# A two-layer graph network with expert passes: the last pass scattered straight into the output, a shorter router, and one turn taken a step sooner

### Which function is being tuned?

```python
x = x + L0_gnn(layernorm(x), ...)
x = x + L0_ffn(layernorm(x))     # top 2 of 8 experts, softmax over the two chosen logits
x = x + L1_gnn(layernorm(x), ...)
x = x + L1_ffn(layernorm(x))     # softmax over 8 logits, then the top 2 with their probabilities

# the expert part of layer 1 (layer 0 has a gate and another activation)
probs = softmax(xf @ Wr.T + br)
top2_prob, top2_idx = top_k(probs, 2)
comb = zeros((n, e)).at[arange(n)[:, None], top2_idx].add(top2_prob)
h = gelu(einsum('nd,edh->enh', xf, W1) + b1[:, None, :])
o = einsum('enh,ehd->end', h, W2) + b2[:, None, :]
y = einsum('ne,end->nd', comb, o)
```

### What was edited?

- Layer 1's running x is kept in the output tensor itself, which gets 257 rows more (769; rows 1 to 512 are returned). The last pass of layer 1 is weighed into `y_last`, half on ScalarE and half on VectorE, and added by one more indirect transfer (`send_last`) after the penultimate pass's transfers (`send_rows`). The read back, the one-hot products, the adds and the store of layer 1 are gone; layer 0 keeps them.
- In the last planned pass of both layers the penultimate pass is transposed at step 3 instead of 4 and weighed at step 4 instead of 5.
- The router picks the two experts straight from the logits; the exponentials and shares are computed after the masks (`weights`). The filler matmuls (`keep_busy`) go from 11 to 2 and from 15 to 6. The mask counts places from 1, with one operation less; the slot rows of the first pass follow its gather in another PSUM bank.
- In layer 0 the branch on further passes is taken at step 5 of the last planned pass, with the planned end as the other arm; in layer 1 it stays behind step 7.

```diff
@@ layer 1 kept in the output
-        x_dram = [nc.dram_tensor(f"x_dram{f}", [N + 1 + 2 * P, D], F32, kind="Internal").ap() for f in range(2)]
+        x_dram = [nc.dram_tensor("x_dram0", [N + 1 + 2 * P, D], F32, kind="Internal").ap(), out]
...
+        FORK = 5
...
+                self.branch_at = FORK if f == 0 else J
@@ SyncE, end of layer 1
-            for t in range(T):
-                sp.wait_ge(x_added, T + t + 1)
-                sp.dma_start(out[t * P:(t + 1) * P, :], x_sb[:, t, :]).then_inc(out_done, 16)
-            sp.wait_ge(out_done, 16 * T)
+            sp.wait_ge(x_kept[1], ex[1].x_store)
@@ GpSimd
+            def send_last(rows, tiles):
+                pool.wait_ge(last_weighed, 2)
+                for s, n in tiles:
+                    pool.indirect_dma_start(out, bass.IndirectOffsetOnAxis(ap=rows[0:n, s:s + 1], axis=0),
+                                            y_last[0:n, s, :], None, compute_op=ALU.add).then_inc(last_sent, 16)
+                pool.wait_ge(last_sent, 16 * len(tiles))
...
+                    rows_of(1, x.base - 1)
+                    n = count_more(1, pool)
+                    with pool.If(n < 1):
+                        send_rows(1, x.base - 2)
+                        send_last(rows_i[:, x.base - 1, :], x.tiles(x.base - 1))
@@ ScalarE and VectorE, last planned pass
-                if j == (5 if x.final(e) else 6) and not first:
+                if j == (4 if x.final(e) else 6) and not first:
                     weigh(x, e - 1)
@@ ScalarE, finish (VectorE has the like for the other half)
+                    if f == 1:
+                        act.wait_ge(x.slots_ready, last + 1)
+                        s, m, a, b, y = back_parts(x, last)[0]
+                        nc.scalar.activation(y_last[0:m, s, a:b], pb[y][0:m, a:b], ACT.Identity,
+                                             scale=at_slot(last, s, m)).then_inc(last_weighed, 1)
+                        return
@@ TensorE, step
-                if j == (4 if x.final(e) else 5) and not first:
+                if j == (3 if x.final(e) else 5) and not first:
                     turn_out(x, e - 1)
@@ VectorE, choose
-                if f == 0:
-                    V.tensor_tensor(rsum[:, :], top[:, :, 1], top[:, :, 0], ALU.subtract).then_inc(rt_logit, 1)
-                    dve.wait_ge(rt_exp, 1)
...
-                ch.link(V.tensor_tensor(pick[:, :, :, :], pick[:, :, :, :],
-                                        bc(tw[:, :, :].rearrange("p t r -> p r t"), 3, NE), ALU.mult))
-                ch.link(V.tensor_tensor(comb[:, :, :], pick[:, 0, :, :], pick[:, 1, :, :], ALU.add))
-
-                V.tensor_scalar(chosen[:, :, :], comb[:, :, :], 0.0, None, ALU.not_equal).then_inc(comb_ready, 1)
+                V.tensor_tensor(chosen[:, :, :], pick[:, 0, :, :], pick[:, 1, :, :], ALU.add).then_inc(comb_ready, 1)
                 dve.wait_ge(comb_ready, f + 1)
+
+            def weights(f):
+                dve.wait_ge(rt_exp, f + 1)
+                new = combp[:, :, 0:NE]
+                if f == 0:
+                    ch.link(V.tensor_tensor(new, logit[:, :, :], chosen[:, :, :], ALU.mult))
+                    ch.link(V.tensor_reduce(rsum[:, :], new, AX_X, ALU.add))
...
@@ VectorE, places
-                node_lo(f, 1, 3)
+                V.tensor_tensor(logit[:, :, :], logit[:, :, :], bc(top[:, :, 0], 2, NE), ALU.subtract).then_inc(rt_logit, 1)
+                node_lo(f, 1, 2)
                 dve.wait_ge(place_psum, f + 1)
...
-                ch.link(V.scalar_tensor_tensor(place[:, :, :], counts, 1.0, chosen[:, :, :], ALU.add, ALU.mult))
-                ch.link(V.tensor_scalar(placep[:, :, 0:NE], place[:, :, :], 1.0, None, ALU.subtract))
+                ch.link(V.scalar_tensor_tensor(placep[:, :, 0:NE], counts, 1.0, chosen[:, :, :], ALU.add, ALU.mult))
                 to_slots(ex[f], 0)
-                ch.link(V.tensor_copy(combp[:, :, 0:NE], comb[:, :, :]))
+                node_lo(f, 2, T)
+                weights(f)
                 split_shares(0, NE, ch)
                 to_aux(ex[f], 0)
-                node_lo(f, 3, T)
@@ VectorE, layer 1 ahead of choose
-            for t in range(T):
-                ch.link(V.tensor_reduce(rmax[:, t:t + 1], logit[:, t, :], AX_X, ALU.max))
-            V.tensor_tensor(logit[:, :, :], logit[:, :, :], bc(rmax[:, :], 2, NE), ALU.subtract).then_inc(rt_logit, 1)
-            dve.wait_ge(rt_exp, 2)
...
             choose(1)
             places(1)
             experts(1)
-            for t in range(T):
-                add_back(1, t)
@@ TensorE
-            keep_busy(1, 11)
+            keep_busy(1, 2)
             positions(0)
...
-            keep_busy(1, 15)
+            keep_busy(1, 6)
             positions(1)
```

More of the change, by code:

```diff
@@ L276, in build_network @@
         back_share = sb("back_share", [P, 2], F32)
+        last_slots = sb("last_slots", [P, 2], F32)
+        last_i = sb("last_i", [P, 2], U32)
         spare_i = sb("spare_i", [P, 2], I32)
@@ L362, in build_network @@
         back_psum = sem("back_psum")
+        last_weighed = sem("last_weighed")
+        last_sent = sem("last_sent")
         x_added = sem("x_added")
@@ L558, in bc, with slot_bank @@
             return u.to_broadcast(shape)
-        def slot_bank(s, n):
-            return pb[7][0:n, 504 + 4 * s:508 + 4 * s]
+        def slot_bank(s, n, first=False):
+            return pb[4 if first else 7][0:n, 504 + 4 * s:508 + 4 * s]
         def at_slot(p, s, n):
@@ L683, in more_experts @@
                 with sp.If(n < 1):
-                    sp.wait_ge(x.y_free, x.base)
-                    reload()
                     if f == 0:
+                        sp.wait_ge(x.y_free, x.base)
+                        reload()
                         next_matrices(x.chunks)
@@ L693, in more_experts @@
                     further(sp, x, n, body)
-                    last = n + (x.base - 1)
-                    sp.wait_ge(x.y_free, last + 1)
-                    reload()
                     if f == 0:
+                        last = n + (x.base - 1)
+                        sp.wait_ge(x.y_free, last + 1)
+                        reload()
                         next_matrices(last * J + (J + AHEAD))
@@ L816, in send_back, with send_rows @@
                 pool.wait_ge(x.rows_ready, 4 * e + 4)
+            def send_rows(f, e):
+                x = ex[f]
                 pool.wait_ge(x.y_act, e + 1)
@@ L825, in send_back, with last_rows_of @@
                 nc.gpsimd.memset(settled[:, f, 1 + e:2 + e], 0.0).then_inc(x.y_free, 1)
+            def last_rows_of():
+                pool.wait_ge(back_tab, 3)
+                nc.gpsimd.tensor_scalar(vacant[:, :], last_slots[:, :], 0.0, None, ALU.is_equal).then_inc(rank_step, 1)
+                pool.wait_ge(rank_step, 6 + 2 * NE + 1)
+                nc.gpsimd.tensor_tensor(vacant[:, :], vacant[:, :], spare_row[:, :], ALU.mult).then_inc(rank_step, 1)
+                pool.wait_ge(rank_step, 6 + 2 * NE + 2)
+                nc.gpsimd.tensor_tensor(vacant[:, :], vacant[:, :], last_slots[:, :], ALU.add).then_inc(rank_step, 1)
+                pool.wait_ge(rank_step, 6 + 2 * NE + 3)
+                nc.gpsimd.tensor_copy(last_i[:, :], vacant[:, :]).then_inc(rank_step, 1)
+                pool.wait_ge(rank_step, 6 + 2 * NE + 4)
+            def send_last(rows, tiles):
[4 more added lines that the diff above has]
+                pool.wait_ge(last_sent, 16 * len(tiles))
             def send_all(f):
@@ L830, in send_all, with more_sends @@
                 follow_order(f)
[L831 to L834, removed]
+                for e in range(x.base - 2):
+                    rows_of(f, e)
+                    send_rows(f, e)
+                rows_of(f, x.base - 2)
+                def more_sends():
                     for i in range(MORE):
                         with pool.If(n > i):
-                            send_back(f, x.base - 1 + i)
+                            if f == 0 or i > 0:
+                                rows_of(f, x.base - 1 + i)
+                            send_rows(f, x.base - 1 + i)
                         nc.gpsimd.memset(settled[:, f, 1 + PASSES + i:2 + PASSES + i], 0.0)
+                if f == 0:
+                    send_rows(0, x.base - 2)
+                    n = count_more(0, pool)
+                    with pool.If(n > 0):
+                        more_sends()
+                else:
+                    rows_of(1, x.base - 1)
[3 more added lines that the diff above has]
+                        send_last(rows_i[:, x.base - 1, :], x.tiles(x.base - 1))
+                    with pool.Else():
+                        send_rows(1, x.base - 2)
+                        more_sends()
+                        last_rows_of()
+                        send_last(last_i, x.tiles(None))
             inv_sqrt(1)
@@ L1063, in experts @@
                 gathered_hi(x, 0, 0)
+                end = x.base - 1
                 for e in range(x.base):
@@ L1066, in experts @@
```

(109 more changed lines are left out.)

37 lines of the change are left out of this document (16 added, 21 removed).

### What did one profiled run look like?

How to read it: one execution, slowest core, us unless ns; L and a number is a source line. 1 busy time by engine, 2 the same in 40 slices (tenths; PEclk the granted TensorE clock), 3 DMA queues, 4 the chain that set the end, 5 groups by cost and what they waited for, 6 DMA issues and landing times.

```text
span 655.0 us, 19993 instructions
## 1 busy us (share of the span) xinstructions
PE 594.3 (91%) x7713; PEld 467.5 (71%) x7713; DVE 513.1 (78%) x1187; ACT 336.6 (51%) x628; POOL 112.6 (17%) x209
## 2 busy tenths in 40 slices
PE   6999999999779989989996699999988999999982
PEld 3647999974469989989995344444446898899981
DVE  5698999967799999998893695355666988979782
ACT  3552000013358887898875342123033978879780
POOL 2000000001050024333141100000003043324241
PEclk8999999999899998999999899999998999999997
DMA  9903000000769899999814940000024796969835
GB/s 294 341 1 131 3 3 4 2 4 3 258 271 327 315 335 320 328 329 306 292 20 91 392 153 0 1 0 1 2 96 154 244 351 190 369 176 360 235 116 153
DMA packets 34601, 114.12 MB, mean 174 GB/s; under 512 B 5056, under 2 KB 5648, under 8 KB 34368
## 3 DMA queue, kind: packets, MB, share of 16 engines
q1 hardware_dynamic: 29616, 107.20, 45.1%
q0 software_dynamic: 2528, 4.26, 4.4%
q10 hardware_dynamic: 2352, 1.23, 0.8%
HBM read 104.22 MB, written 8.45 MB: 172 GB/s over the span
## 4 chain that ended last, share of the span: by engine, by line
PE 65%; DVE 15%; issue 8%; ACT 7%; DMA 3%; POOL 1%; SPq 1%; POOLq 0%; ACTq 0%; DVEq 0%
PE pb L1871 12%; PE pb L1873 11%; PE pb L1872 11%; PE pb L2001 9%; DVE r_split L1192 6%; PE pb L2139 4%; ACT r_split L885 3%; PE pb L2172 2%; PE pb L2174 2%; PE pb L2173 2%; PE pb L1995 2%; PE pb L1994 2%; PE pb L1891 2%; DMA r_stage<-in_chunks 1%; DVE r_work L1680 1%
## 5 line engine op out<-in xcount | busy, mean ns | idle before, releaser
L1192 DVE SCALAR_TENSOR_TENSOR r_split<-r_stage,r_split 128x1024 f16<-128x1024 f32 (+1 forms) x104 | 142.5, 1384 | 17.2 <-ACT r_split L885 16.3
L1871 PE MATMUL pb<-r_work,r_split 128*128 128x144 f16 (+9 forms) x800 | 143.8, 224 | 11.0 <-DVE r_work L1693 4.6
L1873 PE MATMUL pb<-r_work,r_split 128*128 128x144 f16 (+9 forms) x800 | 143.9, 224 | 0.0
L1872 PE MATMUL pb<-r_work,r_split 128*128 128x144 f16 (+9 forms) x800 | 143.9, 224 | 0.0
L885 ACT ACTIVATE r_split<-r_stage 128x1024 f16<-128x1024 f32 (+1 forms) x104 | 121.9, 1188 | 14.9 <-PE pb L2174 12.6
L2172 PE MATMUL pb<-r_work,r_split 128*128 128x64 f16 (+9 forms) x544 | 98.5, 223 | 5.6 <-DVE r_work L1643 2.3
L2173 PE MATMUL pb<-r_work,r_split 128*128 128x64 f16 (+9 forms) x544 | 98.5, 223 | 0.0
L2174 PE MATMUL pb<-r_work,r_split 128*128 128x64 f16 (+9 forms) x544 | 98.5, 223 | 0.0
L1871 PEld LDWEIGHTS pb<-r_work,r_split 128*128 128x128 f16 x800 | 78.2, 99 | 15.0 <-ACT r_split L885 9.2
L2001 PE MATMUL pb<-r_work 128*128 128x256 f16 x512 | 84.4, 274 | 0.0
L1994 PE MATMUL pb<-r_work 128*128 128x64 f16 x512 | 83.9, 193 | 0.1
(11 more groups left out here) (304 smaller groups left out, 1236.1 us busy)
## 6 DMA issues: line engine op xcount, KB each, us to landing
r_stage<-in_chunks SPq DMA_DIRECT2D x72, 512.0 KB, 5.6
r_stage<-in_chunks SPq DMA_DIRECT2D x32, 768.0 KB, 5.6
r_gnn<-in_chunks SPq DMA_DIRECT2D x32, 768.0 KB, 6.5
r_gnn<-in_cheb_lin SPq DMA_DIRECT2D x3, 1024.0 KB, 8.9
x_dram<-x_sb SPq DMA_DIRECT2D x12, 256.0 KB, 6.5
r_split<-in_cheb_lin SPq DMA_DIRECT2D x3, 1024.0 KB, 14.8
x_sb<-x_dram SPq DMA_DIRECT2D x8, 256.0 KB, 5.3
x_sb<-in_x SPq DMA_DIRECT2D x4, 256.0 KB, 3.4
```

What stands on the lines that cost most here:

```text
L1192: V.scalar_tensor_tensor(x.lo(g), x.stage(g), W_SCALE, x.hi(g), ALU.mult, ALU.subtract)\
L1871: MM(o, sh, mh, start=start, stop=False)
L1872: MM(o, sh, ml, start=False, stop=False)
L1873: return MM(o, sl, mh, start=False, stop=stop)
```

### How fast was the old version?

| what | value |
|---|---|
| device time, median of 3 runs | 658.58 us (656.38 to 662.12) |
| the profiled execution's own time, its span | 656.86 us, 655.0 us |
| TensorE, VectorE, ScalarE, GpSimd busy | 91%, 78%, 51%, 17% of the span |
| first scatter of layer 1's penultimate pass issued by GpSimd | at 637.69 us |
| last transposes of layer 1 on TensorE | at 640.27 us |
| read back of x in layer 1 issued | from 643.54 us |
| store of the output issued | from 647.70 us |

### What happened to the run time?

Change in run time: -1.5%.

The changed kernel takes 647.95 us, the median of 4 runs (646.44 to 650.2), beside 657.58 us of the kernel before in the same comparison: a ratio of 0.9854 (95% interval 0.9824 to 0.9884), so 9.6 us or 1.5% faster. The forecast was 644.6 us, 14.0 us faster, with a range of 639.5 to 650.5. The profiled execution after took 650.2 us, with a span of 648.4 beside 655.0: of this pair of profiles 6.6 us can be accounted for, less than the medians differ by.

A forecast was written before the change was run, and what follows sets the result against it. The prediction took the chain of waits at the kernel's end, not TensorE, as the limit. Gains of 8.7, 2.3, 1.2 and 1.8 us sum to about 14: 658.6 - 14.0 = 644.6 us, range 639.5 to 650.5.

The forecast's parts named there:

- The end of the kernel: Layer 1's ending: without read back, adds, one-hot products and store, one more scatter ends near 646.3 us; about 8.7 us gained.
- the forecast's four terms: Gains claimed: kernel end 8.7 us, layer 1's router 2.3, layer 0's router 1.2, end of layer 0 1.8; about 14 us.
- The end of layer 0: Layer 0's last planned pass: read back stays, weighing moves 2.7 us sooner, 1.8 taken as TensorE's own ending is close behind.
- Layer 1's router: Layer 1, logits to first slot mask: about 3.1 us less, but weight loads wait for the experts' order; 2.3 us taken.
- Layer 0's router: Layer 0, ahead of the first slot mask at 181.75 us: fewer operations go; 1.2 us gained.
- The way to slower: Fewer fillers lower both layers' first-pass clock, some 10 us each; layer 0 branch code fetch 3; about 668 us.

### Why was the prediction right in direction and range, and 4 us too large in size?

**Main cause of the gain.** The end of the kernel got shorter, as the last pass is scattered straight into the output instead of going through a read back of x, one-hot products, adds and a store. In the pair of profiles the changed kernel was 1.6 us ahead when layer 1's last pass began and 6.6 us ahead at the end. With that old ending put back alone the kernel took 651.74 us, and 16.1 us passed from the last pass's last activation to the end instead of 11.5: some 4.5 us for the new ending. With the sooner turn undone alone it took 653.4 us, of which the traces show about 3 us (1.7 at the end of layer 0, 1.5 at the end of layer 1). The changed kernel took 647.95 and 647.78 us in two other comparisons, so the medians give 4 and 5.5 us for these two parts, each known only to about 3 us. The routers were never put back alone; what they gave is read from the traces below.

**The sum came closer than its terms.** Measured in the traces, the forecast's four terms add up to about 7.6 us (5.0, 0.1, 1.3 and 1.2) instead of 14, and 0.8 us of the lead went again during layer 1's later passes, which no run explains. The medians differ by 9.6 us in one comparison and 11.9 in another, the pair of profiles by 6.6. That the time lay inside the range was in part luck.

**The end of the kernel was put at 8.7 us and measured 5.0.** The step said that the read back, adds and store go, that the first scatter starts 1.6 us earlier, and that the kernel ends when the last scatter lands. From ScalarE's first activation of layer 1's last pass to the end 28.33 us passed before (626.67 to 655.0) and 23.36 after (625.04 to 648.4). The price of the last scatter was right: 4.2 us from issue to landing, against 4.06 in the sum. Two things were left out. The larger is 2.9 us from landing to the end of the span, where the store before had 0.4: GpSimd waits for the landing and only then goes through its closing DRAIN, an instruction at the end of its program, which takes 2.19 us; in the kernel before a DRAIN of 2.11 us ran while x was still being read back. With that wait moved to SyncE, so that the DRAIN began during the transfer, 1.3 us were left. The smaller is 0.8 us of the scatter's start: its first issue came 10.22 us behind that first activation instead of 11.02, only 0.8 us sooner. GpSimd lost 0.6 us of it where it reads the count of further passes and branches just ahead of the scatter (1.36 us from the weighed rows to the issue instead of 0.78). The sooner turn was also not free for TensorE, which waits for the turned rows one step earlier: 1.25 us in the last pass, none with the turn undone.

**The end of layer 0 was put at 1.8 us and measured 0.1.** The step said that the sooner weighing brings the read back of x forward and that TensorE's own ending is close behind. The read back did come forward, from 354.04 to 350.65 us, but TensorE's ending fell back: the planned way now lies behind the arm for further passes, and at that branch, in the middle of a pass that TensorE limits, it stood still for 4.1 us and then ran for some 3 us at its lower clock level (granted clock 0.50, 1.2 GHz, from 348 to 350 us). It went from 1.6 us ahead of the kernel before to 4.3 behind. With the planned arm put first the stop left the pass, steps came 1.89 us apart, and the layer norm came 3 us sooner; the stop then lay behind the arm, where the kernel before has one of 7.0 us while it waits for the read back. The branch instruction itself is recorded with 5.05 us where TensorE jumped over the other arm and with 0.08 us where the planned arm came first. The Trainium skill says on its page "Runtime: NRT & Kernel Launch", section "Instruction fetch mechanics", that a taken branch to a target outside the instructions held at that time waits for a fetch by DMA. The trace agrees in part: the stop of 4.1 us follows the taken jump, and the instruction queues moved four packets from 341.99 to 344.93 us, where the kernel with the planned arm first moved one (341.63 to 342.51) and none more in that pass before 347.71. But the branch ended 1.6 us after the last of these packets, so that a fetch fills the whole stop is not shown. What stays open is the total: in times the kernel with the planned arm first is no faster (647.28 against 647.78 us, each known to about 2 us).

**Layer 1's router was put at 2.3 us and measured 1.1 to 1.8.** The step said that the first mask comes 3.1 us sooner, and that the order of the experts, 1.6 us sooner, holds some of it back. The mask came 3.11 us sooner behind the logits (3.17 instead of 6.28), the order 1.98 us (6.78 instead of 8.76). But the time from the first mask to the first activation grew from 4.12 to 5.14 us. Most of that, by the trace, is VectorE's new order of work, which no run changed: the shares, moved behind the mask, and the order of the experts come ahead of its copy of the gathered nodes, which were ready at 494.12 us and were copied from 495.24 (498.30 and 498.38 before); TensorE's first products came 4.30 instead of 3.50 us behind the mask. Another 0.8 us went between steps 3 and 4 of the first pass (5.27 instead of 4.48 us), where the clock is the likely cause: TensorE ran at a granted clock of 0.50 from 495 to 501 us, the kernel before only from 500 to 503. That the nine fillers fewer brought this about was not tested. By step 7 of the first pass 1.3 us of the 3.1 were left in this pair of profiles; in the other runs with the new router 1.1 to 1.8.

**Layer 0's router was put at 1.2 us and measured 1.16** at the first activation (186.61 instead of 187.77 us), or 1.4 counted from its logits, which came 0.24 us later than before. From the fourth pass on the lead was 1.6 us.

**The way to slower had the clock far off in size, and the branch about right.** It priced a fall of the clock at 10 us in each layer and code at the branches at 3 us. The clock did stand at 0.50 from 178 to 184 us in layer 0, where the kernel before had 0.80 to 1.00 (its own fall, to 0.50, lay from 176 to 178), but the masks came so much sooner that both layers still gained. The stop at the branch was 4.1 us long.

### What carries over to other kernels?

Price a branch by which arm is taken, and by where the jump falls. Here the layer norm came 3 us sooner in the traces when the arm that usually runs stood first and its closing jump fell where TensorE had nothing to do, though the times do not show it. Where a kernel ends with a transfer of GpSimd, let another engine wait for the landing, so that GpSimd's own ending runs during the transfer: 1.5 us in the trace here, too little for the times to show. And where a long tail is replaced by one transfer, count from its landing to the end of the span as a term of its own.

### What did the runs show of the hardware that was not expected?

- A taken jump over an arm made TensorE stand still for 2.1 to 4.3 us in the seven profiles with the branch inside layer 0's last pass, and for 7.0 us in the kernel before. The branch instruction itself is recorded with 3.4 to 5.2 us in the seven (8.0 before) and with 0.08 us where it was not taken. VectorE stood still for 3.40 and 3.58 us where it left the planned arm behind layer 0; 2.2 and 2.0 us of that lie after everything that it needed had arrived.
- An indirect accumulating scatter of 96 rows of 2 KB took 4.1 to 4.3 us from issue to landing in all six profiles that have it, each time right behind the landing of the one before.
- Behind that scatter 2.9 us passed before the span ended where GpSimd waited for it, 2.2 of them in GpSimd's closing DRAIN, and 1.3 us where SyncE waited; behind the plain store of the kernel before it was 0.4 us.
